# GNN edge attention on one core: the last row of every second chunk fetched one by one by two other engines

## The chip, the cores and the metric

One NeuronCore of a Trainium2 chip runs the whole kernel. The metric is the device time of one execution in microseconds (us), as the median of three runs. The engines are named as in the profile: PE (matrix products), DVE (vector), ACT (scalar and activation), POOL (GpSimd), SP (which here only starts transfers). A "q" behind a name (SPq, ACTq, POOLq) marks what the engine's instruction sequencer does by itself: register arithmetic, waits on semaphores, the start of a DMA.

## The reference, cut to what matters

There are 12500 nodes with 128 features, and 400000 edges, sorted by target `dst`, with random sources `src`. After a layer norm and a ReLU, each node gets `h = x @ W_node.T` in 4 heads of 32. Each edge gets an attention score from its source, its target and its own features, and each node the softmax-weighted sum of its sources' `h`:

```python
h_src = h[src]
att = jnp.sum(jnp.concatenate([h_src, h_tgt, e], axis=-1) * a, axis=-1)
att = jnp.where(att > 0, att, 0.2 * att)
m = jnp.maximum(jax.ops.segment_max(att, tgt, num_segments=num_nodes), 0.0)
ex = jnp.exp(att - m[tgt])
...
h_prime = jax.ops.segment_sum(w[:, :, None] * h_src, tgt, num_segments=num_nodes)
x = x + h_prime
```

What matters for this change is `h[src]`: 400000 rows are fetched by an index that is only known at run time.

## The kernel before

**Start.** The first 140 us or so normalize the nodes and write a table in HBM with one row of 132 floats (528 bytes) for each node: 4 heads of 32 values and the head's source score. At the same time POOL gathers pieces of `dst` to find each node's first edge. Then POOL gathers the rows of chunk 0, scatters seeds into HBM (98 scatters), and goes on to chunk 1.

**Main loop.** The sorted edges are cut into 128 runs of 3125, one for each partition. A chunk is 25 successive edges of every run, so there are T = 125 chunks and one step for each. The last chunk is worked in two parts (16 and 9 slots). A slot is one edge of each of the 128 runs. For each chunk:

- SP (`load_chunk`, `load_ids`, `load_feats`, L315 to L365) loads the source indices `src_c`, the targets `dst_c`, the edge features `feat_c` and the seeds `seed_c` of the chunk into one of two buffers. Before chunk t it waits until DVE has done the terms of step t-2. After the loads of chunk t it waits for `dump_ready` of step t-2 and stores that step's results (`store_running`, L357).
- POOL (`gather_chunk`, L435 to L441) waits for `src_c` and issues one indirect DMA for each of the 25 slots (the helper's line is L388). Each brings 128 table rows, one to a partition, into `rows`.
- PE computes the edge scores (L518).
- DVE (`chunk`, L778 to L847) prepares the targets, waits at L816 for the 25 slots of `rows`, and adds their source scores. Then come leaky ReLU, running maximum, exponents from ACT, and two long operations: the product of rows and weights (L842) and the running sum over the run (L771, `sums`).
- ACT (`exps`, `widen`, `empty`) computes the exponents (L580, L581), widens the decay factors (L588), and copies the sums of the step before into `dump` (L596, L597), which releases SP's store.

All per-chunk buffers are double. The loops are unrolled in pairs by the helper `pairwise`: the first steps stand alone, then a hardware loop of two steps a turn. The order on each engine is that of the code, and engines meet only at semaphores. On DVE the rows are awaited so:

```python
dve.wait_ge(rows_in[src_b], 16 * CHUNK * (came + 1))
rows_h = rows[:, src_b, lo:hi, :].rearrange("p c (h w) -> p h w c", h=H)
dve.tensor_tensor(att_t, att_t, rows_h[:, :, HD, :], ALU.add).then_inc(scored, 1)
```

**End.** Runs that share a node are merged, and 98 gathers fetch the last running sum of each node, from which the output is written.

Of the kernel before, what the change touches and what calls it, by code (L numbers as in the profile page):

```python
# [7 lines left out]
I32 = mybir.dt.int32  # L8
ALU = mybir.AluOpType
# [3 lines left out]
P = 128  # L13
# [13 lines left out]
CHUNK = 25  # L27
SLOTS = CHUNK + 1
CUT = 16
GROUP = 7  # L30
OUT_GROUP = 7
# [8 lines left out]
TABS = 4  # L40
# [3 lines left out]
def gnn_kernel(nc, x, src, dst_runs, dst, heads, run_edges, feats, w_node, w_node_t, w_edge, a_cols, out):  # L44
    E, N, D = dst.shape[0] * dst.shape[1], out.shape[0], out.shape[1]
    H = 4
    HD = D // H
    FE = w_edge.shape[1]
    RUN = E // P
    T = RUN // CHUNK  # L50
    STEPS = T + 1
    PAIRS = SLOTS // 2
    KT = N // P
    HW = HD + 1
    W = H * HW
    RW = W + H
    QP, QT = PIECE_PARTS, E // (PIECE_PARTS * PIECE)
    NG, NO = KT // GROUP, KT // OUT_GROUP
    assert E == QP * QT * PIECE and RUN == T * CHUNK and T % 2 == 1 and N == KT * P and KT % (2 * GROUP) == 0


    table = nc.dram_tensor("table", (N, W), F32).ap()
# [14 lines left out]
    with ExitStack() as ctx:  # L77
        def sb(name, shape, dt=F32):
            return ctx.enter_context(nc.sbuf_tensor(name, shape, dt))

        def sem(name):
            return ctx.enter_context(nc.semaphore(name))
# [75 lines left out]
        rows = sb("rows", [P, 2, CHUNK, W])  # L158
        keep = sb("keep", [P, H, SLOTS])
        seed_s = sb("seed_s", [P, H, SLOTS])  # L160
# [49 lines left out]
        def pair(name):  # L210
            return [sem(f"{name}{b}") for b in range(2)]
# [26 lines left out]
            sem("summed"))  # L238
        dump_ready, dumped = sem("dump_ready"), pair("dumped")
        gmax_diag, gmax_spread, tail_max, tail_scale, tail_scaled, tail_sums, tail_row_in, merged_ready, merged_out = (  # L240
            sem("gmax_diag"), sem("gmax_spread"), sem("tail_max"), sem("tail_scale"), sem("tail_scaled"), sem("tail_sums"),
# [11 lines left out]

        def pairwise(eng, n, step, lagging=None, lag=1, more=0, after=0):

            def both(t, b, before):
                step(t, b, before)  # L260
                if lagging and not (isinstance(t, int) and t < lag):
                    if lag == 1:
                        lagging(t - 1, 1 - b, before if b else before - 1)
                    else:
                        lagging(t - 2, b, before - 1)

            peeled = 2 + n % 2 + more
            for t in range(peeled):
                both(t, t % 2, t // 2)
            with eng.Fori(0, (n - after - peeled) // 2) as j:  # L270
                for i in range(2):
                    both(peeled + 2 * j + i, (peeled + i) % 2, (peeled + i) // 2 + j)
            for t in range(n - after, n):
                both(t, t % 2, t // 2)
            if lagging:
                for t in range(n - lag, n):
                    lagging(t, t % 2, t // 2)

# [26 lines left out]
        def _(sp):  # L305
# [18 lines left out]
            for b in range(2):  # L324
                load_ids(b, b)


# [17 lines left out]
            sp.dma_start(first_edge_v, fe_i[:, :]).then_inc(first_out, 16)  # L345

            sp.wait_ge(run_seed_in, 16)
            for b in range(2):
# [3 lines left out]

            def store_running(t, b, before):
# [6 lines left out]
            def load_chunk(t, b, before):  # L360
# [6 lines left out]
            pairwise(sp, T, load_chunk, store_running, lag=2)  # L367
            store_running(T, T % 2, T // 2)


# [15 lines left out]
        def _(pool):  # L386
            def gather(to, rows_of, idx):
                return pool.indirect_dma_start(to, None, rows_of, bass.IndirectOffsetOnAxis(ap=idx, axis=0))  # L388
# [44 lines left out]

            def gather_chunk(t, b, before):
# [5 lines left out]
                for c in range(CUT if last else CHUNK, CHUNK):  # L440
                    gather(rows[:, b, c, :], table, src_c[:, b, c:c + 1]).then_inc(end_in, 16)  # L441

            def gather_and_seed(t, b, before):
                gather_chunk(t, b, before)
                if isinstance(t, int) and t == 0:
                    place_seeds()

            pairwise(pool, T, gather_and_seed, after=2)


# [81 lines left out]
        def _(act):  # L532
# [42 lines left out]
            pairwise(act, NG, stage_seeds)  # L575

            def exps(t, b):
# [12 lines left out]

            def empty(t, b, before):
# [7 lines left out]
            def weights(t, b, before):  # L599
                exps(t, b)  # L600
                widen(t, b)

            pairwise(act, STEPS, weights, empty, after=2)

# [15 lines left out]
        def _(dve):  # L620
            step = 0
# [121 lines left out]
            step = 0  # L743
# [28 lines left out]

            def chunk(t, b, before):
                lo, hi = slots_of(t)
                n = hi - lo
                slots = n + 1
                part = isinstance(t, int) and t == T
                src_b = (T - 1) % 2 if part else b  # L778
# [30 lines left out]
                if part:  # L809
                    dve.wait_ge(end_in, 16 * (CHUNK - CUT))  # L810
                elif n < CHUNK:
                    dve.wait_ge(rows_in[src_b], 16 * (CHUNK * came + CUT))
                else:
                    dve.wait_ge(rows_in[src_b], 16 * CHUNK * (came + 1))
                rows_h = rows[:, src_b, lo:hi, :].rearrange("p c (h w) -> p h w c", h=H)
                dve.tensor_tensor(att_t, att_t, rows_h[:, :, HD, :], ALU.add).then_inc(scored, 1)  # L816
                dve.wait_ge(scored, t + 1)
# [14 lines left out]

                dve.memset(rows_h[:, :, HD, :], 1.0)
                dve.wait_ge(exps_ready, t + 1)

# [5 lines left out]
                dve.tensor_copy(terms_t[:, :, :, 0], sums_old[:, :, :, old])  # L841
                dve.tensor_tensor(terms_t[:, :, :, 1:slots], rows_h, share_t[:, :, None, :].to_broadcast([P, H, HW, n]), ALU.mult).then_inc(terms_ready, 1)  # L842

# [4 lines left out]

            pairwise(dve, STEPS, chunk, after=2)
            at_end = CHUNK - CUT  # L850
# [104 lines left out]
```

## Time and profile before

| | |
|---|---|
| median of 3 runs | 4347.11 us (4345.38 to 4350.40) |
| profiled execution | 4349.26 us, of it 4347.5 us span |
| start up to the end of chunk 0's gathers and of the scatters | about 299 us |
| main loop | 299 to about 4182 us |
| merge and output | about 165 us |
| POOL busy | 3257.6 us, 75% of the span |
| DVE, ACT, PE busy | 2324.4, 1298.1, 781.7 us |

POOL's busy share is that of its DMA instructions alone; what it idles between two of them has a releaser of its own in the list of waits. A wait says who released an engine, not that the wait cost time: the question is always which wait ends last in a step. The chain of waits follows the work back from the last instruction, and it may change over to a chain that ends at the same moment.

### The profile page before, as it was taken

The numbers are of one execution on the slowest core, as the hardware profiler recorded it, in microseconds if no ns is written. First come the engines' busy times: TensorE is split into PE (matmuls) and PEld (weight loads), VectorE is DVE, ScalarE is ACT, GpSimd is POOL, SyncE is SP. The second block draws the span as 40 slices with busy tenths as digits, with TensorE's granted clock in tenths as the row PEclk, the third lists the DMA queues.
The fourth block names the chain that finished last, engine by engine and source line by source line (L and its number), as shares of the span: only waits on it lengthen the run. The fifth ranks groups of instructions, "written<-read, shape, count | busy, mean of one in ns | idle before, by whom it ended". The sixth has DMA issues, their size and how long they took to land.

```text
span 4347.5 us, 19395 instructions
## 1 busy us (share of the span) xinstructions
PE 781.7 (18%) x3576; PEld 763.9 (18%) x3576; DVE 2324.4 (53%) x2930; ACT 1298.1 (30%) x927; POOL 3257.6 (75%) x3435
## 2 busy tenths in 40 slices
PE   4101212121212121111112121212121211111110
PEld 4101212121212121111112121212121211111110
DVE  7115555555646465555555555556464655555553
ACT  3203333232323232323232333323232323232320
POOL 6777777777777777777777777777777777777757
PEclk8555555555555555555555555555555555555555
DMA  6414444444444444444444444444444444444444
GB/s 190 142 24 128 152 128 151 129 146 134 142 138 138 142 133 148 128 152 128 152 128 152 127 152 128 147 133 143 137 140 141 135 145 128 152 127 152 128 140 141
DMA packets 224224, 597.83 MB, mean 138 GB/s; under 512 B 118529, under 2 KB 131329, under 8 KB 207569
## 3 DMA queue, kind: packets, MB, share of 16 engines
q1 hardware_dynamic: 113104, 366.56, 23.2%
q0 software_dynamic: 111104, 231.13, 20.4%
q14 instruction: 13, 0.10, 0.0%
q8 instruction: 3, 0.05, 0.0%
HBM read 359.85 MB, written 237.57 MB: 137 GB/s over the span
## 4 chain that ended last, share of the span: by engine, by line
POOL 52%; issue 22%; DMA 11%; ACT 8%; DVE 5%; PE 1%; SPq 1%; POOLq 0%; ACTq 0%; DVEq 0%
POOL rows L388 48%; DMA src_c<-in_src 7%; ACT dump L596 7%; DMA rows<-table,src_c 3%; POOL seeds L391 2%; POOL dump L388 1%; PE banks L482 1%; DMA dump<-running,last_idx 1%; DVE xn L715 1%; SPq L357 0%; PE banks L475 0%; DVE top L771 0%; DVE att L816 0%; ACT expd L580 0%; DVE expd L836 0%
## 5 line engine op out<-in xcount | busy, mean ns | idle before, releaser
L388 POOL DMA_INDIRECT rows<-table,src_c x3125 | 2960.7, 947 | 955.9 <-issue 935.1
L518 PE MATMUL banks<-wscore,feat_c 128*128 128x8 f32 x3250 | 714.5, 362 | 3314.8 <-DVE banks L842 3292.5
L518 PEld LDWEIGHTS banks<-wscore,feat_c 128*128 128x128 f32 x3250 | 702.7, 331 | 3326.8 <-DVE banks L842 3133.8
L771 DVE TENSOR_TENSOR_SCAN sums<-fade_w,banks 128x3432 f32<-128x3432 f32 (+1 forms) x126 | 913.4, 7249 | 4.3
L816 DVE TENSOR_TENSOR att<-att,rows 128x100 f32<-128x100 f32 (+1 forms) x126 | 43.7, 347 | 1601.3 <-DMA rows<-table,src_c 1601.2
L580 ACT ACTIVATE expd<-expo 128x100 f32<-128x100 f32 (+1 forms) x126 | 36.0, 286 | 2606.7 <-DVE expo L831 2606.7
L596 ACT ACTIVATE dump<-sums 128x3300 f32<-128x3300 f32 (+1 forms) x126 | 773.9, 6142 | 0.3 <-DVE sums L771 0.3
L842 DVE TENSOR_TENSOR banks<-rows,banks 128x3300 f32<-128x3300 f32 (+1 forms) x126 | 765.2, 6073 | 0.0
L588 ACT ACTIVATE fade_w<-fade 128x3432 f32<-128x3432 f32 (+1 forms) x126 | 383.4, 3043 | 83.4 <-DVE fade L838 83.4
L388 POOL DMA_INDIRECT dump<-running,last_idx x98 | 100.6, 1027 | 31.7 <-issue 27.4
L391 POOL DMA_INDIRECT seeds<-seed_val,seed_idx x98 | 95.2, 971 | 29.9 <-issue 29.9
L799 DVE COPY seed_s<-tgt_s 128x4 f32<-128x4 f32 x126 | 20.9, 166 | 136.4 <-DMA seed_c<-seeds 136.4
L388 POOL DMA_INDIRECT dump<-in_dst,piece_i x56 | 53.5, 955 | 26.3 <-issue 15.8
L841 DVE COPY banks<-sums 128x132 f32<-128x132 f32 x126 | 52.0, 413 | 12.9
L836 DVE SCALAR_TENSOR_TENSOR expd<-expo,expd 128x100 f32<-128x100 f32 (+1 forms) x126 | 33.1, 262 | 39.7 <-ACT banks L581 39.7
L771 DVE TENSOR_TENSOR_SCAN top<-keep,att_s 128x104 f32<-128x104 f32 (+1 forms) x126 | 47.0, 373 | 10.0
L388 POOL DMA_INDIRECT sums<-in_dst,piece_i x42 | 40.0, 953 | 12.8 <-issue 12.8
L771 DVE TENSOR_TENSOR_SCAN tgt_s<-keep,seed_s 128x104 f32<-128x104 f32 (+1 forms) x126 | 47.0, 373 | 4.3
L597 ACT ACTIVATE dump<-top 128x100 f32<-128x100 f32 (+1 forms) x126 | 48.9, 388 | 0.0
L885 DVE COPY fin_top<-dump 128x28 f32<-128x28 f32 x14 | 2.5, 182 | 82.9 <-DMA dump<-running,last_idx 82.9
L614 ACT ACTIVATE d<-fin_top 128x28 f32<-128x28 f32 x14 | 3.2, 226 | 131.0 <-DVE fin_top L885 131.0
L572 ACT ACTIVATE seed_idx<-seed_at 128x7 int32 (+1 forms) x14 | 2.9, 207 | 130.2 <-DMA seeds<-seed_val,seed_idx 111.6
(140 smaller groups left out, 740.8 us busy)
## 6 DMA issues: line engine op xcount, KB each, us to landing
running<-dump SPq DMA_DIRECT2D x124, 1700.0 KB, 6.5
feat_c<-in_feats SPq DMA_DIRECT2D x125, 832.0 KB, 7.9
rows<-table,src_c POOLq DMA_INDIRECT x3125, 2.5
rows<-in_x SPq DMA_DIRECT2D x21, 448.0 KB, 3.9
table<-tab SPq DMA_DIRECT2D x14, 462.0 KB, 4.9
out<-fade_w SPq DMA_DIRECT2D x14, 448.0 KB, 4.6
seeds<-blank SPq DMA_DIRECT2D x5, 1250.0 KB, 12.7
seed_c<-seeds SPq DMA_DIRECT2D x125, 50.0 KB, 7.6
```

What stands on the lines that cost most here:

```text
L388: return pool.indirect_dma_start(to, None, rows_of, bass.IndirectOffsetOnAxis(ap=idx, axis=0))
L391: return pool.indirect_dma_start(rows_of, bass.IndirectOffsetOnAxis(ap=idx, axis=0), values, None)
L482: last = pe.matmul(banks[:, 4 + i // 3, (i % 3) * RW:(i % 3 + 1) * RW], ht[:, g % 2, i * P:(i + 1) * P], wc[:, :], start=True, stop=True)
L518: last = pe.matmul(banks[:, 7, SCORES + i * 2 * H:SCORES + (i + 1) * 2 * H], feat_c[:, b, i, :], wscore[:, :, :].rearrange("p a h -> p (a ...
L588: act.activation(narrow4(fade_w[:, b, :, :, :], slots), narrow(fade[:, b, :, :], slots)[:, :, None, :].to_broadcast([P, H, HW, slots]), AC ...
L596: act.activation(dump[:, b, 0:hi - lo, 0:W].rearrange("p c (h w) -> p h w c", h=H), narrow4(sums[:, b, :, :, :], slots)[:, :, :, 1:slots], ...
L597: act.activation(dump[:, b, 0:hi - lo, W:RW].rearrange("p c h -> p h c"), narrow(top[:, b, :, :], slots)[:, :, 1:slots], ACT.Copy).then_in ...
L715: last = dve.tensor_scalar(xn[:, g % 2, i, :], x_all[g % 2][:, (g // 2 * GROUP + i) * D:(g // 2 * GROUP + i + 1) * D], mv[:, g, i, 0:1], r ...
L771: return dve.tensor_tensor_scan(dst_ap, factors, plus, 0.0, ALU.mult, combine)
L816: dve.tensor_tensor(att_t, att_t, rows_h[:, :, HD, :], ALU.add).then_inc(scored, 1)
L841: dve.tensor_copy(terms_t[:, :, :, 0], sums_old[:, :, :, old])
L842: dve.tensor_tensor(terms_t[:, :, :, 1:slots], rows_h, share_t[:, :, None, :].to_broadcast([P, H, HW, n]), ALU.mult).then_inc(terms_ready, 1)
```

## The change

In every odd chunk (1, 3, ..., 123: 62 of them) POOL gathers only slots 0 to 23. The 128 rows of slot 24 come into a buffer of their own, `own` (128 partitions, 2 buffers, 132 floats), by 128 separate DMAs of one row each. Their indices are loaded by SP into `own_i` (one partition, 128 integers, double), from there 32 at a time into registers of the issuing engine, and each DMA takes its table row from a register. The 128 rows are four parts of 32. SP fetches part 0 in its step 2k and part 1 in its step 2k+1, behind the loads of the chunk and ahead of the wait for the dump; ACT fetches parts 2 and 3 in the two steps before that chunk's, behind `empty`. For chunk 1 SP fetches all four parts before the main loop. DVE waits for the four parts at the place where it waits for `rows`, and treats the slot in three small instructions of its own: the score added, the ones set, the product. Since `own` alternates with every second chunk, the loops are unrolled by four (`fourwise`).

```diff
+BY_SP = 32
+BY_ACT = 32
+AT_ONCE = 32
...
+            def load_own_ids(o, b):
+                with nc.allow_non_contiguous_dma("one index of each run"):
+                    sp.dma_start(own_i[:, b, :], src[:, bass.ds(o * (2 * CHUNK) + 2 * CHUNK - 1, 1)].rearrange("p o -> o p")).then_inc(own_ids_in, 16)
...
+            def fetch(part, at, size, b):
+                _, picked = nc.values_load_multi_w_load_instructions(
+                    own_i[0:1, b, at:at + size], engines=(mybir.EngineType.SP,), min_val=0, max_val=N - 1,
...
+                for i in range(size):
+                    sp.dma_start(own[at + i:at + i + 1, b, :], table[bass.ds(picked[i], 1), :]).then_inc(own_in[part][b], 16)
...
+            sp.wait_ge(own_ids_in, 32)
+            sp.sem_inc(sp_past, 1)
+            for part in range(len(PARTS)):
+                fetch_part(part, 0)
+
             sp.wait_ge(run_seed_in, 16)
...
+            def load_and_fetch(t, b, before, r, turn):
+                load_chunk(t, b, before, r, turn)
+                if isinstance(t, int) and not 2 <= t < 2 * OWN:
+                    return
+                sp.wait_ge(own_ids_in, 16 * (before + 1))
+                sp.sem_inc(sp_past, 1)
+                fetch_part(b, r // 2)
+                if b and not (isinstance(t, int) and t >= 2 * OWN - 1):
+                    load_own_ids(before + 1, 1 - r // 2)
...
-                for c in range(CUT if last else CHUNK):
+                for c in range(CUT if last else CHUNK - b):
                     gather(rows[:, b, c, :], table, src_c[:, b, c:c + 1]).then_inc(rows_in[b], 16)
...
+            def empty_and_fetch(t, b, before, r, turn):
+                empty(t, b, before, r, turn)
+                if not (isinstance(t, int) and t >= 2 * OWN - 2):
+                    act.wait_ge(own_ids_in, 16 * (before + 2))
+                    act.sem_inc(act_past, 1)
+                    fetch_part(2 + b, 1 - r // 2)
...
+                if own_b is not None:
+                    own_h = own[:, own_b, :].rearrange("p (h w) -> p h w", h=H)
+                    for part, (first, end) in enumerate(PARTS):
+                        dve.wait_ge(own_in[part][own_b], 16 * (end - first) * (turn + 1))
+                    dve.tensor_tensor(att_t[:, :, g:n], att_t[:, :, g:n], own_h[:, :, HD:HW], ALU.add)
...
+                if own_b is not None:
+                    dve.tensor_tensor(terms_t[:, :, :, n], own_h, share_t[:, :, g:n].to_broadcast([P, H, HW]), ALU.mult)
```

How the instructions stand, first on SP in the main loop. Before, from one `running` store to the next (L270 is the loop, an ISA row is register arithmetic for the DMA behind it):

```order
L357 DMA running<-dump 128x3400
L316 ISA
L316 DMA src_c<-in_src 128x25
L317 DMA dst_c<-in_dst_runs 128x26
L320 ISA
L320 DMA feat_c<-in_feats 128x1664
L365 ISA
L365 DMA seed_c<-seeds 128x100
L357 ISA
L357 DMA running<-dump 128x3400
```

Of the change, an odd step in the same loop (L330, L331, L338, L403, L395 are the old L316, L317, L320, L365, L357; L371 is one row's fetch):

```order
L403 DMA seed_c<-seeds 128x100
L409 ISA
L367 TENSOR_LOAD own_i
L371 ISA
L371 DMA own<-table 1x132
...
L335 ISA
L335 DMA own_i<-in_src 1x128x1
L395 ISA
L395 DMA running<-dump 128x3400
```

Between the loads of a chunk and the next store there now stand one register load and 32 pairs of arithmetic and DMA (one pair is shown), and in odd steps the load of the next indices.

On ACT, before, the second half of the main loop:

```order
L580 ACTIVATE expd<-expo 128x100
L581 ACTIVATE banks<-expo 128x100
L588 ACTIVATE fade_w<-fade 128x3432
L252 ISA
L596 ACTIVATE dump<-sums 128x132x25
L597 ACTIVATE dump<-top 128x4x25
L270 REGISTER_ALU
L270 COMPARE_AND_BRANCH
```

Of the change, a step of its loop, from the widening to the next exponents:

```order
L645 ACTIVATE fade_w<-fade 128x3432
...
L653 ACTIVATE dump<-sums 128x132x25
L654 ACTIVATE dump<-top 128x4x25
...
L628 TENSOR_LOAD own_i
L632 ISA
L632 DMA own<-table 1x132
...
L636 REGISTER_ALU
L637 ACTIVATE expd<-expo 128x100
```

The 32 fetches of a step stand behind both copies into `dump` and ahead of the next step's exponents. On POOL the loop's gathers go from 25 and 25 to 24, 49 (25 and 24) and 25.

## Rows read from the trace of the kernel before

**Rows 1.** The page: groups (busy, mean ns | idle, releaser), and a DMA's us to landing.

```profile
L388 POOL DMA_INDIRECT rows<-table,src_c x3125 | 2960.7, 947 | 955.9 <-issue 935.1
...
L816 DVE TENSOR_TENSOR att<-att,rows 128x100 f32<-128x100 f32 (+1 forms) x126 | 43.7, 347 | 1601.3 <-DMA rows<-table,src_c 1601.2
...
L841 DVE COPY banks<-sums 128x132 f32<-128x132 f32 x126 | 52.0, 413 | 12.9
...
rows<-table,src_c POOLq DMA_INDIRECT x3125, 2.5
```

**Rows 2.** Timeline, middle of the loop: start us, us, engine, what [idle <-releaser].

```profile
1990.92 0.35 DVE L816 TENSOR_TENSOR att<-att,rows 128x100 f32<-128x100 f32 x1 [12.95 <-DMA rows<-table,src_c]
...
1993.08 0.29 ACT L580 ACTIVATE expd<-expo 128x100 f32<-128x100 f32 x1 [20.93 <-DVE expo L831]
...
2003.83 0.35 SPq L357 DMA_DIRECT2D running<-dump  x1
2004.39 0.33 SPq L316 DMA_DIRECT2D src_c<-in_src  x1
...
2004.82 1.02 SPq L317 DMA_DIRECT2D dst_c<-in_dst_runs  x1
...
2006.03 1.17 SPq L320 DMA_DIRECT2D feat_c<-in_feats  x1
...
2007.39 1.32 SPq L365 DMA_DIRECT2D seed_c<-seeds  x1
...
2019.72 0.95 POOL L388 DMA_INDIRECT rows<-table,src_c  x1 [0.30 <-issue]
```

**Rows 3.** The same view, one step on.

```profile
2020.98 0.95 POOL L388 DMA_INDIRECT rows<-table,src_c  x1 [0.30 <-issue]
...
2022.27 0.33 DVE L816 TENSOR_TENSOR att<-att,rows 128x100 f32<-128x100 f32 x1 [13.05 <-DMA rows<-table,src_c]
...
2034.88 0.35 SPq L357 DMA_DIRECT2D running<-dump  x1
```

**Rows 4.** Chain of waits, ACT: start us, us, what.

```profile
1994.43 0.04 ACTq L579
...
1997.18 6.18 ACT dump L596
2003.37 0.19 ACT dump L597
...
2003.57 0.06 SPq L357
```

**Rows 5.** Chain of waits, SP and what its transfer brings.

```profile
2004.25 0.05 SPq L316
...
2004.33 0.03 SPq L316
...
2004.39 6.38 DMA src_c<-in_src
...
2010.80 0.02 POOLq L436
```

**Rows 6.** Single lines of SP: duration ns min/median/max, first and last start.

```profile
L317 SPq DMA_DIRECT2D dst_c<-in_dst_runs x125: 434/1032/1293, 13.2 to 4134.1; - x125
...
L343 SPq DMA_DIRECT2D fe<-fe x1: 772/772/772, 147.3 to 147.3; - x1
```

**Rows 7.** Timeline before the main loop, SP.

```profile
165.06 0.34 SPq L345 DMA_DIRECT2D first_edge<-fe_i  x1
...
298.82 0.34 SPq L350 DMA_DIRECT2D seeds<-run_seed  x1
...
312.98 0.33 SPq L316 DMA_DIRECT2D src_c<-in_src  x1
...
313.35 0.43 SPq L317 DMA_DIRECT2D dst_c<-in_dst_runs  x1
313.82 0.43 SPq L320 DMA_DIRECT2D feat_c<-in_feats  x1
```

More of the change, by code:

```diff
@@ L239, in gnn_kernel @@
         dump_ready, dumped = sem("dump_ready"), pair("dumped")
+        own_ids_in, own_in, sp_past, act_past = sem("own_ids_in"), [pair(f"own_in{part}_") for part in range(len(PARTS))], sem("sp_past"), sem("act_past")
         gmax_diag, gmax_spread, tail_max, tail_scale, tail_scaled, tail_sums, tail_row_in, merged_ready, merged_out = (
@@ L252, in at_least, with pairwise, both, fourwise @@
                 eng.wait_ge(s, value)
-        def pairwise(eng, n, step, lagging=None, lag=1, more=0, after=0):
-            def both(t, b, before):
-                step(t, b, before)
+        def pairwise(eng, n, step, lagging=None, lag=1, after=0, period=2):
+            def both(t, r, turn):
+                step(t, r, turn)
                 if lagging and not (isinstance(t, int) and t < lag):
[L262 to L267, printed above, removed]
+                    lagging(t - lag, (r - lag) % period, turn if r >= lag else turn - 1)
+            peeled = period + (n - after) % period
             for t in range(peeled):
[L269 to L272, printed above, removed]
+                both(t, t % period, t // period)
+            with eng.Fori(0, (n - after - peeled) // period) as j:
+                for i in range(period):
+                    both(peeled + period * j + i, (peeled + i) % period, (peeled + i) // period + j)
             for t in range(n - after, n):
-                both(t, t % 2, t // 2)
+                both(t, t % period, t // period)
             if lagging:
                 for t in range(n - lag, n):
-                    lagging(t, t % 2, t // 2)
+                    lagging(t, t % period, t // period)
+        def fourwise(eng, n, step, lagging=None, lag=1, after=0):
+            def halved_turn(what):
+                return lambda t, r, turn: what(t, r % 2, 2 * turn + r // 2, r, turn)
+            pairwise(eng, n, halved_turn(step), lagging and halved_turn(lagging), lag, after, 4)
         assert NG % 2 == 0
@@ L345, in _, with fetch_part @@
             sp.dma_start(first_edge_v, fe_i[:, :]).then_inc(first_out, 16)
+            def fetch(part, at, size, b):
+                _, picked = nc.values_load_multi_w_load_instructions(
+                    own_i[0:1, b, at:at + size], engines=(mybir.EngineType.SP,), min_val=0, max_val=N - 1,
+                    skip_runtime_bounds_check_because="src holds node numbers, as for the gathers")
+                for i in range(size):
+                    sp.dma_start(own[at + i:at + i + 1, b, :], table[bass.ds(picked[i], 1), :]).then_inc(own_in[part][b], 16)
+            def fetch_part(part, b):
+                lo, hi = PARTS[part]
+                for at in range(lo, hi, AT_ONCE):
+                    fetch(part, at, min(AT_ONCE, hi - at), b)
+            for i in range(TABS):
+                sp.wait_ge(table_out[i], 16 * len(range(i, NG, TABS)))
+            sp.wait_ge(own_ids_in, 32)
+            sp.sem_inc(sp_past, 1)
+            for part in range(len(PARTS)):
+                fetch_part(part, 0)
             sp.wait_ge(run_seed_in, 16)
@@ L437, in gather_chunk, with gather_and_seed @@
                 last = isinstance(t, int) and t == T - 1
-                for c in range(CUT if last else CHUNK):
+                for c in range(CUT if last else CHUNK - b):
                     gather(rows[:, b, c, :], table, src_c[:, b, c:c + 1]).then_inc(rows_in[b], 16)
[L440 to L444, printed above, removed]
+                if last:
+                    for c in range(CUT, CHUNK):
+                        gather(rows[:, b, c, :], table, src_c[:, b, c:c + 1]).then_inc(end_in, 16)
+            def gather_and_seed(t, b, before, r, turn):
+                gather_chunk(t, b, before, r, turn)
                 if isinstance(t, int) and t == 0:
                     place_seeds()
-            pairwise(pool, T, gather_and_seed, after=2)
+            fourwise(pool, T, gather_and_seed, after=2)
             pool.wait_ge(dumped[0], 16 * ((STEPS + 1) // 2))
@@ L575, in _, with fetch_part @@
             pairwise(act, NG, stage_seeds)
+            def fetch_part(part, b):
+                lo, hi = PARTS[part]
+                _, picked = nc.values_load_multi_w_load_instructions(
+                    own_i[0:1, b, lo:hi], engines=(mybir.EngineType.Activation,), min_val=0, max_val=N - 1,
+                    skip_runtime_bounds_check_because="src holds node numbers, as for the gathers")
+                for i in range(hi - lo):
+                    act.dma_start(own[lo + i:lo + i + 1, b, :], table[bass.ds(picked[i], 1), :]).then_inc(own_in[part][b], 16)
             def exps(t, b):
```

38 lines of the change are left out of this document (25 added, 13 removed).

## The prediction

> **What bounds the kernel now.** I read the page first: POOL is the busiest engine, 3125 gathers into `rows` of 947 ns, with 955.9 us of idle time between them put down to "issue", and DVE idles 1601.3 us at L816 for those rows [rows 1]. So DVE waits for POOL. (2960.7 + 955.9) / 3125 = 1.253 us a gather; the timeline shows the same rhythm, a gather at 2019.72 and the next at 2020.98, though a chunk ends between them [rows 2, 3]. A step of 25 gathers is 25 x 1.252 = 31.3 us.
>
> Does POOL ever wait for its indices? In the chain of waits `src_c` is issued at 2004.39 and lands 6.38 us later, and POOL's sequencer passes its wait for it at 2010.80 [rows 5]. But the last gather of the chunk at work only starts at 2019.72 and the next chunk's first at 2020.98 [rows 2, 3]: the sequencer stood eight gathers ahead of the engine. The indices come 10.2 us before they are needed. That slack matters below. The loop behind it: rows of a step arrive (L816, 1990.92), ACT empties the step before, SP stores and loads (2003.83 to 2008.71), `src_c` lands at 2010.8, POOL could start.
>
> **What is removed.** 62 odd chunks lose one gather each: 62 x 1.252 = 77.6 us, all on the path that sets the end, since POOL goes from gather to gather without a wait. An odd step then takes 24 x 1.252 = 30.05 us, and the mean of a pair is 30.7.
>
> **What is added on SP.** Each step gets one register load and 32 DMAs of one row. The nearest rows for one DMA with register arithmetic are `src_c`'s: arithmetic 0.05 at 2004.25, a move 0.03 at 2004.33, the DMA 0.33 at 2004.39 [rows 2, 5]. From the end of one DMA to the start of the next with arithmetic between them it is 0.19 us (2004.82 + 1.02 = 2005.84 to 2006.03) [rows 2]. That makes 0.33 + 0.19 = 0.52 us a row. Below it, 0.37 is the distance of two plain DMAs without arithmetic (312.98 to 313.35) [rows 7]. Above it, the 127-partition copy L343 took 0.77 (with the 0.19: 0.96), and L317 behind the large store has a median of 1.03 (1.22 with it) [rows 6]. I take 0.52, since L317 takes 0.43 where no large transfer stands ahead of it (313.35) [rows 7]: the long ones wait for 1.7 MB of the store, and a row of 528 bytes leaves nothing to wait for. The register load of 32 integers is in no row. At least it is 0.05 us, one register instruction; above, 32 of those and one trip to memory of 2.5 us as a gather's landing [rows 1], 4.1 us. I take 2, in between.
>
> A fetch of 32 rows: 32 x 0.52 + 2 = 18.6 us (13.8 to 39 and more by the ends). SP's step: 5.1 us for store and loads (2003.57 to 2007.39 + 1.32) [rows 2, 4], 18.6 for the fetch, 0.3 as the mean of the index load: 24.1 of 30.7 us. Before, SP sat idle from 2008.71 to 2034.6 [rows 2, 3]; that idle time hides the fetch. Behind the fetch in SP's queue is the store of the dump and behind that the next `src_c`. SP would have to be over 30.7 a step, that is 0.73 us a row, before these slip step by step.
>
> **What is added on ACT.** The same 18.6 us, behind `empty`. What matters is whether they start when the copies end or when they are queued. The chain shows the sequencer at L579, which stands behind L596 and L597 in the order, at 1994.43, though L596 only starts at 1997.18 and L597 at 2003.37 [rows 4]. So the sequencer runs ahead of the two copies, and the fetch should start at about 1994.5. The Trainium skill, "Perfetto Trace Analysis", section "DVE / Act Engine Instruction", says that such an instruction goes into a wait queue and the sequencer then takes the next. ACT's sequencer needs 1.4 us from the exponents (1993.08) to there, with the fetch 20.0 of 30.7 us. The next exponents come at 1993.08 + 31.3 = 2024.4; the fetch ends at 2013.1. Part 3 of an odd chunk is fetched in just this window and must have landed when DVE reads it: 2013.1 + 2.5 = 2015.6 against 2022.27 - 1.25 = 2021.0. It fits by 5.4 us, and 10.2 us of slack to POOL's indices lie behind.
>
> **What is added on DVE and elsewhere.** Three small instructions in odd steps: a product over 128x132 like L841 (0.41 us) [rows 1], two over 128x4 that are smaller still: under 1 us in a step with 13 us of idle time [rows 2]. I cost them at nothing; they would count in full, 62 x 1 = 62 us at most, only if DVE's idle time were gone. The four waits on DVE put the rest of its step behind SP and ACT; POOL does not wait for that within the 10.2 us.
>
> **Before the loop** SP fetches 128 rows: 128 x 0.52 + 4 x 2 = 75 us, between its last store at 165.06 and the wait that ends at 298.82 for the seeds [rows 7]: 133 us are there. It stays hidden up to 0.98 us a row.
>
> **Sum.** 4349.3 - 77.6 + 0 = 4271.7 for the profiled execution. That one is 2.2 us over the median of the three runs, 4347.1, so I forecast 4270 for the median, a ratio of 0.982.
>
> **A page on the register load.** No row has its price. The Trainium skill, "Runtime: NRT & Kernel Launch", says a register load from HBM costs about 200 ns a register even in bulk. Here it is from the core's own memory, which no run so far shows; by it 32 registers are 6.4 us (an estimate), SP's step 28.5 and ACT's 24.4: still hidden. By "DMA: Bandwidth & Descriptors", section "Latency and other measured facts", the floor is about 0.6 us, and SP's step 22.7.
>
> **Rivals.**
>
> *A, a row costs SP more than 0.73 us.* Then SP is the bound, and each step lasts what SP needs. For it: L343's 0.77 for a copy of odd shape; against it: all 128-partition DMAs without a large one ahead take 0.33 to 0.43 [rows 2, 7]. At 0.80 us a row: 5.1 + 0.3 + 2 + 25.6 = 33.0, 1.7 over today's 31.3, over 122 steps (the number that fetch) 207 us more: 4560. At L343's 0.96 it is 38.1: 5180. SP's store and next loads would come late, and POOL would wait for `src_c`. Slower; chance 0.15.
>
> *B, SP and ACT can't start DMAs at the same time.* The rows show that a DMA waits for the one ahead (L317's 1.02 behind store and `src_c`, 0.43 without) [rows 2, 7]; if that holds across engines, ACT's fetch stands still during SP's 5.1 us, and where both fetch, each row takes 2 x 0.333 = 0.67 instead of 0.52, at most 32 x 0.15 = 4.7 us more each. With the dear register load (+ 2.1) ACT's step is 20.0 + 5.1 + 4.7 + 2.1 = 31.9, SP's 30.9. The step is ACT's: 0.6 over today's, 122 x 0.6 = 73, so 4420. It decides only where all of this comes together: with the load at 2 us ACT is at 29.8 and the forecast stands. The same page on DMA, section "Queues, rings and completion order", says that SP and ACT have no descriptor generator of their own. Chance 0.08.
>
> *C, ACT starts the DMAs only after its copies* (2003.55 instead of 1994.47). Then its step is 10.5 + 18.6 = 29.1, part 3 lands at 2024.7, 3.7 us late for DVE, which the 10.2 us take up: still 4270. But ACT is the bound from (30.7 - 10.5 - 2) / 32 = 0.57 us a row; at 0.62 its step is 32.3, 1.0 over: 4470. Against it: the sequencer's lead [rows 4]. Chance of that price 0.05.
>
> *D, the gather was not the bound*: the loop over `src_c` is what lasts 62.6 us for two steps and the time stays at 4347. Against it: POOL passes the wait 10.2 us early. The same time would come if transfers of 64 rows a step slowed `src_c` from 6.4 to over 16 us. Chance 0.05.
>
> *E, partly hidden*: SP or ACT need between 30.7 and 31.2 us. 4290 to 4338; chance 0.05.
>
> **How the numbers follow.** Forecast 0.62 (4264 to 4290, its own range: 3 us less by the gathers' spread, 20 us more for single steps at loop ends that run over), A 0.15, B 0.08, C 0.05, D 0.05, E 0.05. The range is to hold 8 in 10: forecast, E, D, B and C are 0.85, which reaches from 4262 to 4475; A alone is left out. About 0.2% is what a measurement of this kernel can tell from no change. Faster: forecast, E and a small part of B, 0.69. Same: 0.06. Slower: A, C and most of B, 0.25.
>
> **What would show it.** In the changed kernel's profile: gathers of `rows` down to 3063 with the same 947 ns and 0.30 us between them; the fetches of a step on SP 0.5 us apart, and SP idle some 6 us before each store; ACT's first fetch of a step starting before its copies into `dump` have ended; DVE's wait in odd steps still for `rows` and not for `own`; POOL's wait for `src_c` passed several gathers early. Wrong would be: POOL idle at a chunk's start, released by `src_c`; SP without idle time; the exponents released by ACT's own queue.

## The result, and the profile after

The change runs in 4271.47 us (4270.68 to 4272.29), beside 4347.85 for the kernel before on the same chip: a ratio of 0.9824 (0.9807 to 0.9841). The forecast was 4270. The profiled execution has a span of 4269.3 us against 4347.5, 78.2 us less, where the sum had 77.6.

The page of the changed kernel, its span and the groups that answer to [rows 1]. L436 is the gather's line now, L889 the waiting addition of the slots from `rows`, L888 that of the slot from `own`:

```profile
span 4269.3 us, 43889 instructions
...
L436 POOL DMA_INDIRECT rows<-table,src_c x3063 | 2900.6, 947 | 939.4 <-issue 914.3
...
L889 DVE TENSOR_TENSOR att<-att,rows 128x100 f32<-128x100 f32 (+1 forms) x126 | 42.8, 339 | 779.3 <-DMA rows<-table,src_c 779.2
L888 DVE TENSOR_TENSOR att<-att,own 128x4 f32<-128x4 f32 x62 | 10.9, 175 | 736.6 <-DMA rows<-table,src_c 736.6
```

There are 3063 gathers of 947 ns, and their idle time is still put down to "issue": (2900.6 + 939.4) / 3063 = 1.254 us each, as before. 62 x 1.254 = 77.7 us. The whole gain is the gathers that are gone.

What DVE and POOL wait for (engine, line, releaser, us in total, times, longest):

```profile
DVE att L889 <- DMA rows<-table,src_c: 779.2, 62, 13.1
DVE att L888 <- DMA rows<-table,src_c: 736.6, 62, 12.3
...
POOL rows L436 <- DMA src_c<-in_src: 20.1, 66, 0.3
```

DVE waits in odd steps too for `rows`, not for `own`: L888 only stands first behind the same wait. POOL's longest wait for `src_c` is 0.3 us, the gap it has between any two gathers. So neither the single rows nor the later indices hold anything up.

SP's side of the timeline of the change, one step and the start of the next, answering to [rows 2, 3]:

```profile
2032.79 0.40 SPq L395 DMA_DIRECT2D running<-dump  x1
2033.39 0.37 SPq L330 DMA_DIRECT2D src_c<-in_src  x1
...
2040.24 13.36 SPq L371 DMA_DIRECT2D own<-table  x32
2063.07 0.38 SPq L395 DMA_DIRECT2D running<-dump  x1
2069.60 0.35 SPq L330 DMA_DIRECT2D src_c<-in_src  x1
```

A step has 32 single-row DMAs in 13.36 us, 0.42 us each, behind a register load. From 2040.24 + 13.36 = 2053.60 to 2063.07 SP sits idle. Then something that the prediction did not have: from the store's end at 2063.45 to `src_c` at 2069.60 it takes 6.1 us, where in the step before it took 0.2 (2032.79 + 0.40 to 2033.39). That is the return to the start of the loop, every fourth step. It eats into the 10.2 us of slack of the indices and no further. The return alone is not what is dear: e1 below has the same loop of four steps without the fetches, and its return takes 0.55 us (2060.32 + 0.35 to 2061.22):

```profile
2060.32 0.35 SPq L393 DMA_DIRECT2D running<-dump  x1
2061.22 0.33 SPq L330 DMA_DIRECT2D src_c<-in_src  x1
```

ACT's side:

```profile
2025.79 0.45 ACTq L632 DMA_DIRECT2D own<-table  x1
2026.27 6.19 ACT L653 ACTIVATE dump<-sums 128x3300 f32<-128x3300 f32 x1
2026.40 6.05 ACTq L632 DMA_DIRECT2D own<-table  x16
...
2032.60 7.85 ACTq L632 DMA_DIRECT2D own<-table  x15
2052.52 0.29 ACT L637 ACTIVATE expd<-expo 128x100 f32<-128x100 f32 x1 [19.89 <-DVE expo L904]
```

The first single-row DMA starts at 2025.79, before the copy L653 starts at 2026.27, 17 of them are out before the copies end at 2032.6, and the last ends at 2040.45, 12 us before the next exponents. The sequencer's lead, read in the kernel before from one register instruction [rows 4], holds for DMAs too.

The prices (line, instruction, count, duration in ns min/median/max, first and last start):

```profile
L367 SPq TENSOR_LOAD <-own_i x126: 2032/2151/2794, 166.0 to 4031.4; - x126
...
L371 SPq DMA_DIRECT2D own<-table x4032: 219/225/322, 168.3 to 4047.0; - x192
...
L628 ACTq TENSOR_LOAD <-own_i x122: 2117/2147/2223, 335.4 to 4048.1; - x122
...
L632 ACTq DMA_DIRECT2D own<-table x3904: 213/213/1233, 337.7 to 4064.8; - x196
```

And the same line of ACT in the 4.3 us in which SP issues its large transfers:

```profile
L632 ACTq DMA_DIRECT2D own<-table x6: 213/605/1002, 2033.7 to 2037.9; - x6
```

There the DMA takes 605 ns in the median instead of 213. So ACT's DMAs are slowed while SP starts its large transfers, which was one half of rival B's mechanism. ACT's 32 rows take 14.7 us here (2025.79 to 2040.45) and 12.2 where SP's loads are not beside them (e3 below), so it costs ACT some 2.5 us, which its 12 idle ones cover. By the Trainium skill, "DMA: Bandwidth & Descriptors", section "Queues, rings and completion order", neither engine has a descriptor generator of its own; this row is in line with that, though it does not show where the two meet. The other half of rival B, that two fetches side by side slow each other, is not there: in e7 below ACT starts 16 rows in 5.75 us, 0.37 from one to the next, while SP starts rows of its own.

Two of the change's DMA queues (packets, MB, share of 16 engines): ACT's, and the one that brings code:

```profile
q10 hardware_dynamic: 7808, 2.08, 0.3%
q14 instruction: 369, 3.02, 0.2%
```

7808 packets for ACT's 3904 rows are two for each row, so a row is one piece of data and one of signal. Code is 369 packets and 3.02 MB, where it was 13 and 0.10 before (14 packets in e1 and e5, which have the loop of four steps but no fetches).

### The profile page after: what moved, and what is told of

The parts are those of the page before. It is cut to its first block, busy times and chain, and to the rows that moved or that the text cites. A ratio compares the mean times of both kernels' runs of the same rounds, so it can differ in the third digit from the quotient of the medians.

```text
span 4269.3 us, 43889 instructions
## 1 busy us (share of the span) xinstructions
PE 782.6 (18%) x3576; PEld 764.7 (18%) x3576; DVE 2329.2 (55%) x3116; ACT 1297.7 (30%) x927; POOL 3196.0 (75%) x3373
## 3 DMA queue, kind: packets, MB, share of 16 engines
q10 hardware_dynamic: 7808, 2.08, 0.3%
q14 instruction: 369, 3.02, 0.2%
## 4 chain that ended last, share of the span: by engine, by line
POOL 50%; issue 23%; DMA 11%; ACTq 8%; DVE 4%; SPq 3%; ACT 1%; PE 1%; POOLq 0%; DVEq 0%
POOL rows L436 45%; DMA src_c<-in_src 7%; ACTq L632 5%; DMA rows<-table,src_c 3%; ACTq L628 2%; POOL seeds L439 2%; POOL dump L436 2%; SPq L371 1%; SPq L395 1%; DMA dump<-running,last_idx 1%; POOL sums L436 0%; DVE top L837 0%; PE banks L531 0%; ACT dump L654 0%; DVE att L889 0%
## 5 line engine op out<-in xcount | busy, mean ns | idle before, releaser
L436 POOL DMA_INDIRECT rows<-table,src_c x3063 | 2900.6, 947 | 939.4 <-issue 914.3
L653 ACT ACTIVATE dump<-sums 128x3300 f32<-128x3300 f32 (+1 forms) x126 | 773.5, 6139 | 0.3 <-DVE sums L837 0.3
L919 DVE TENSOR_TENSOR banks<-rows,banks 128x3300 f32<-128x3300 f32 (+1 forms) x126 | 751.5, 5964 | 0.0
L889 DVE TENSOR_TENSOR att<-att,rows 128x100 f32<-128x100 f32 (+1 forms) x126 | 42.8, 339 | 779.3 <-DMA rows<-table,src_c 779.2
L888 DVE TENSOR_TENSOR att<-att,own 128x4 f32<-128x4 f32 x62 | 10.9, 175 | 736.6 <-DMA rows<-table,src_c 736.6
L436 POOL DMA_INDIRECT dump<-running,last_idx x98 | 99.4, 1014 | 31.7 <-issue 28.4
L436 POOL DMA_INDIRECT dump<-in_dst,piece_i x56 | 53.4, 954 | 26.4 <-issue 15.9
L436 POOL DMA_INDIRECT sums<-in_dst,piece_i x42 | 39.9, 950 | 12.8 <-issue 12.8
```

Source lines behind the costliest of these rows:

```text
L889: dve.tensor_tensor(att_t[:, :, 0:g], att_t[:, :, 0:g], rows_h[:, :, HD, :], ALU.add).then_inc(scored, 1)
L919: dve.tensor_tensor(terms_t[:, :, :, 1:g + 1], rows_h, share_t[:, :, None, 0:g].to_broadcast([P, H, HW, g]), ALU.mult).then_inc(terms_read ...
```

## The experiments

All ratios are against the kernel before, run beside the kernel on the same chip, with a 95% interval.

| run | what differs | us | ratio |
|---|---|---|---|
| change | | 4271.5 | 0.9824 (0.9807 to 0.9841) |
| e6 | the change, run again beside e5, e7 and e8 | 4263.4 | 0.9810 (0.9796 to 0.9823) |
| e1 | 24 gathers, no fetches | 4266.3 | 0.9819 (0.9802 to 0.9835) |
| e2 | fetches, and 25 gathers | 4341.1 | 0.9989 (0.9980 to 0.9999) |
| e5 | only the loops by four | 4343.8 | 0.9996 (0.9987 to 1.0005) |
| e9 | change, SP's loop written out | 4263.1 | 0.9806 (0.9790 to 0.9822) |
| e3 | ACT fetches after its copies | 4472.8 | 1.0292 (1.0275 to 1.0309) |
| e10 | 48 rows a step on SP, 16 on ACT | 4275.9 | 0.9835 (0.9819 to 0.9851) |
| e11 | 56 and 8 | 4682.9 | 1.0773 (1.0755 to 1.0791) |
| e12 | 56 and 8, SP's loop written out | 4547.3 | 1.0460 (1.0442 to 1.0477) |
| e4 | single rows in 3 of 4 chunks, 48 rows a step on SP, 48 on ACT | 4304.3 | 0.9904 (0.9888 to 0.9921) |
| e8 | the same, 45 and 51 | 4503.8 | 1.0363 (1.0347 to 1.0379) |
| e7 | as e4, SP's loop written out | 4224.9 | 0.9721 (0.9706 to 0.9736) |

### Where the gain is: e1, e2, e5, e6

e1 takes the fetches away and keeps the 24 gathers, so slot 24 of the odd chunks is computed from zeros (the same `return` stands in ACT's `fetch_part`):

```diff
             def fetch_part(part, b):
-                lo, hi = PARTS[part]
-                for at in range(lo, hi, AT_ONCE):
-                    fetch(part, at, min(AT_ONCE, hi - at), b)
+                return
...
-                    for part, (first, end) in enumerate(PARTS):
-                        dve.wait_ge(own_in[part][own_b], 16 * (end - first) * (turn + 1))
```

> Leaves out the 128 single-row fetches of the odd chunks (and DVE's waits for them): slot 24 of odd chunks is computed from zeros. POOL gathers 24 and 25 slots as in the change. Theory (the fetches are wholly hidden and the gain is the 62 gathers alone): the same time as the change, 4271 us, within 3 us. Rival (the fetches cost something that the prediction did not see, a contention of DMA or of code loading, and the gathers are worth more than 1.25 us each): faster than the change, below 4265 us.

e2 keeps the fetches and gives POOL its 25th gather back:

```diff
-                for c in range(CUT if last else CHUNK - b):
+                for c in range(CUT if last else CHUNK):
...
-                    dve.wait_ge(rows_in[src_b], 16 * g * (came + 1))
+                    dve.wait_ge(rows_in[src_b], 16 * CHUNK * (came + 1))
```

> The fetches stay as in the change, but POOL gathers all 25 slots in odd chunks too (slot 24 is gathered and not used). Theory (only the removed gathers count, the fetches lie in idle time): the time of the kernel before, 4348 us, within 4 us. Rival (part of the gain comes from something else, such as the loop unrolled by four): below 4340 us; a cost of the fetches would show as more than 4352 us.

Both ran on one chip, beside 4346.1 before. Without the fetches the missing gathers bring 79.8 us (4346.1 to 4266.3). With the fetches in both, from e2 to e6 below, they bring 0.9989 - 0.9810 = 1.79% of 4346, 78 us. The fetches alone (e2) cost nothing. That is the forecast's account. The chain of waits of the change has ACT's sequencer at 8%, which looks like a cost; e1, which has none of ACT's fetches, is not faster than the change by more than the intervals allow, so it is a chain that ends at the same moment. Both runs came out between the theory and the rival that were written down for them: e1 2 us under its 4268, e2 3 us under its 4344. e2 is 5 us under before, a little more than its interval allows for no change, so I held the unrolling against before:

```diff
-            pairwise(sp, T, load_chunk, store_running, lag=2)
+            fourwise(sp, T, load_and_fetch, store_running, lag=2, after=2)
```

(and so on ACT, DVE and POOL, with 25 gathers and without fetches)

> The kernel before with only the loops unrolled by four instead of two: 25 gathers in every chunk, no single-row fetches. The run with fetches and all 25 gathers came out 5 us (0.1%) under the kernel before. Theory (the unrolling takes nothing from the path, since POOL goes from gather to gather): the time of before, ratio 1.000, within 0.1%. Rival (the unrolling is worth those 5 us, and the gathers taken off are worth less than 77.6 us): ratio 0.9985 to 0.999.

> The change itself, on one chip with the unrolled kernel, to hold it against before without a difference between chips. Theory: 0.9824 of before, 4270 us. Against the run without fetches (0.9819) a cost of the fetches of 0 to 5 us.

The unrolling is worth nothing that can be measured (0.9996). The change itself is at 0.9810 here, e1 was at 0.9819 in its own set of runs: with the fetches it is not slower than without. e2 and e6 come out some 4 us better than the count of gathers says, which is 0.1%. POOL's gathers in those traces have means of 945 instead of 947 ns; 2 ns x 3100 are 6 us, so that is the size of it, but what makes a gather 2 ns shorter no run tells.

### How the fetch on ACT is hidden: e3

```diff
                 if not (isinstance(t, int) and t >= 2 * OWN - 2):
+                    act.wait_ge(dump_ready, t + 1)
                     act.wait_ge(own_ids_in, 16 * (before + 2))
```

> ACT waits for the end of its copies into the dump buffer before it fetches, so that its sequencer can't run ahead of them (rival C of the prediction made true). ACT's fetch should then start some 9 us later in its step. With the 16.5 us that a fetch takes on ACT its step is 10.5 + 16.5 = 27 us of 30.7, and part 3 lands at about 2001.3 + 16.5 + 2.5 = 2020.3 on the clock of the change's trace, close to DVE's need at 2021.5. Theory (there was room without the run-ahead): 4271 us, within 3 us. Rival (the run-ahead is what hides the fetch): over 4290 us, with DVE released by own instead of rows.

4472.8 us: 201 us over the change and 3% slower than before, for one wait. Waits of e3:

```profile
ACT expd L637 <- issue: 1156.9, 60, 21.2
DVE att L889 <- DMA own<-table: 1017.4, 61, 17.3
...
POOL rows L436 <- DMA src_c<-in_src: 227.2, 76, 5.3
```

DVE now waits for `own` in odd steps (16.7 us each time). In 60 others ACT's exponents wait for "issue", that is, for ACT's own sequencer. The chain of waits in two steps:

```profile
2031.82 0.19 ACT dump L654
...
2032.18 5.36 ACTq L628
...
2063.28 5.08 ACTq L628
...
2080.53 4.97 DMA own<-table
...
2085.63 0.17 DVE att L889
```

The copies end at 2032.01, and the register load then takes 5.36 us (5.24 in the median of 122), not 2.15. Each time it starts as SP's store of 1.7 MB goes out, which waits for the same copies. The load at 2032.18 meets that store alone, since SP's next transfer goes out at 2039.78 there, and the one at 2063.28 (5.08 us) has SP's four loads behind the store; so it goes with the store. SP's own register loads, which start 4 to 6 us behind it, take 2.4 us in the median in this run. Behind ACT's load stand 12.2 us of rows, and in odd steps 4.97 us from the last row's issue until it has landed, where I had put a gather's 2.5. (SP's large transfers were issued 12 us before that; why the row takes twice a gather's time is not shown.) So ACT's step is 10.5 + 5.4 + 0.2 + 12.2 = 28.3 us, and there come 2.7 us from the fetch's end (2049.9) to the exponents at 2052.63 in steps at ACT's return, or 5.0 for the landing and 2.2 of DVE's work up to the exponents: 31.0 and 35.1 for the two steps, over the 30.7 that there are. Without ACT's return they are 28.1 and 34.7. The four steps together last 129 us (2052.63 to 2181.82) in place of 122.8, and (129 - 122.8) x 30.5 = 190 of the 201 us. The place (the sequencer's lead) was right and decides over 200 us; my expectation of 4271 for this run was wrong by three terms that all come from being late: the load, the landing and ACT's return (2.5 us without work before the exponents at 2052.63).

### Where SP's cover ends: e10, e11, e12, e9

e10, e11 and e12 change two numbers, and in e12 and e9 SP's loop is written out; that is all that e9 changes. e12's edit in part:

```diff
-BY_SP = 32
-BY_ACT = 32
+BY_SP = 56
+BY_ACT = 8
```

```diff
-            fourwise(sp, T, load_and_fetch, store_running, lag=2, after=2)
+            for t in range(T):
+                load_and_fetch(t, t % 2, t // 2, t % 4, t // 4)
+                if t >= 2:
+                    store_running(t - 2, t % 2, t // 2 - 1)
...
```

> The change with 48 rows a step on SP and 16 on ACT, looped: the fetch on SP lasts 48 x 0.418 + 3.3 = 23.4 us, SP's step 5.1 + 0.35 + 23.4 = 28.8. The prediction's point from which SP is the bound is a step of 30.7. By the prediction's sum alone: still hidden, 4263 to 4271. With the return (6.1 us, up to 9 where SP comes late) four steps are 121.4 to 124.3 against 122.8 for POOL: 4265 to 4310 us.

> 56 rows a step on SP, 8 on ACT, looped: fetch 56 x 0.418 + 3.8 = 27.2 us, SP's step 32.65. Rival A of the prediction made true. By its rule (step of SP without the return): 32.65 against 31.3 before, 122 x 1.35 over 4345, 4510 us. With 8 us for each return: 138.6 us for four steps against 125.2 before, 30.5 x 13.4 over 4345: 4750 us.

> As the run with 56 and 8 rows, SP's main loop written out in full, so without a return. Theory (rows, register loads and returns add up on SP): 4510 us, some 240 under the looped one. Rival (the return is not the cause of what is over): the time of the looped one.

> The change with SP's main loop written out in full, nothing else. In the change SP's return to the start of its loop costs 6.1 us every fourth step, against 10 us of idle time before its store. Theory (the return is hidden in the change): 4263 to 4271 us, ratio 0.981 to 0.982. Rival (part of it counts already): below 0.980.

48 rows a step are the edge: 4275.9, which is 12.8 us (0.3%) over e9 on the same chip, and SP's sequencer has 59% of its chain. 56 rows make SP the bound. e12, SP (timeline), and the first line of its chain by engine:

```profile
2065.67 0.42 SPq L330 DMA_DIRECT2D src_c<-in_src  x1
...
2097.73 0.55 SPq L335 DMA_DIRECT2D own_i<-in_src  x1
2098.34 0.58 SPq L395 DMA_DIRECT2D running<-dump  x1
2098.97 0.43 SPq L330 DMA_DIRECT2D src_c<-in_src  x1
```

```profile
SPq 69%; issue 22%; POOL 4%; DVE 2%; PE 1%; DMA 1%; ACT 0%; POOLq 0%; DVEq 0%; ACTq 0%
```

No idle time is left: the store goes out right behind the index load. A step is 2098.97 - 2065.67 = 33.3 us, 33.1 in the mean of four (2032.85 to 2165.21). By rival A's way of reckoning that is (33.1 - 31.3) x 122 = 220 over before: 4567; measured 4547. Some 10 of the 20 us between them are the slack of the indices, which has to be used up first (an estimate). I had expected 4510, from a step of 32.65. e11, looped:

```profile
2084.19 0.35 SPq L330 DMA_DIRECT2D src_c<-in_src  x1
...
2116.40 0.38 SPq L395 DMA_DIRECT2D running<-dump  x1
2123.41 0.36 SPq L330 DMA_DIRECT2D src_c<-in_src  x1
```

A step of 2123.41 - 2084.19 = 39.2 us where the loop returns, 6.6 us of it between the store's end and `src_c` (2116.40 + 0.38 to 2123.41). The loop has 29 turns and so 28 such returns, and 135.6 us between the two kernels are 4.8 us each. I had expected 8, from e4, and with it 4750 us, or 4510 without a return; 4683 is neither. The kernel pays the return only in part. In the trace the transfers behind `src_c` at the return are issued in 0.37, 0.33 and 0.33 us, where otherwise some take over 1; that this is the rest of it is argued, not shown.

In the change itself the return costs nothing that can be measured: e9 is at 0.9806, where e6 is at 0.9810.

### A version that beats both: e4, e8, e7

With 0.42 us a row there was room for more. e4 fetches slot 24 in three of four chunks, 48 rows a step by each engine, from three buffers:

```diff
+    BY_SP_AT = {0: ((0, 0, 0, 48),), 1: ((0, 0, 48, 64), (1, 0, 0, 32)), 2: ((1, 0, 32, 64), (2, 0, 0, 16)), 3: ((2, 0, 16, 64),)}
+    BY_ACT_AT = {1: ((0, 1, 64, 112),), 2: ((0, 1, 112, 128), (1, 1, 64, 96)), 3: ((1, 1, 96, 128), (2, 1, 64, 80)), 0: ((2, 0, 80, 128),)}
...
-                for c in range(CUT if last else CHUNK - b):
+                for c in range(CUT if last else CHUNK - (r > 0)):
```

> Slot 24 is fetched row by row in three of four chunks (93 instead of 62), 48 rows a step by SP and 48 by ACT in place of 32 and 32. By the prices of the change's trace (row 0.418 us, register load 67 ns a register) SP's step is 5.1 + 0.5 + 48 x 0.418 + 3.2 = 28.9 us, ACT's 1.4 + 20.1 + 3.2 and about 3 for its DMAs that meet SP's large ones = 27.7 us, both under the mean step of 24.25 x 1.252 = 30.4 us. Theory (POOL stays the bound): 31 more gathers off, 4271.5 - 31 x 1.252 = 4233 us. Rival (the two engines share one generator of descriptors, and where both fetch a row takes 2 x 0.22 and more): SP's step goes over 30.4 and the time stays over 4245 us, up to the 4271 of the change.

4304.3: 33 us slower than the change with 31 gathers less. The chain by engine, and SP's timeline at a return:

```profile
SPq 58%; issue 27%; POOL 9%; DVE 2%; DMA 2%; PE 1%; ACTq 0%; ACT 0%; POOLq 0%; DVEq 0%
```

```profile
1960.95 0.40 SPq L395 DMA_DIRECT2D running<-dump  x1
1961.55 0.37 SPq L329 DMA_DIRECT2D src_c<-in_src  x1
...
1990.82 0.40 SPq L395 DMA_DIRECT2D running<-dump  x1
1999.35 0.36 SPq L329 DMA_DIRECT2D src_c<-in_src  x1
```

SP is the bound. Its step without a return fits (1961.55 to 1990.82 is 29.3 us), but from the store's end at 1991.22 to `src_c` it takes 8.1 us at the return, and 9.2 at the next. Four steps are 124.8 us (1999.35 to 2124.19, the next return's `src_c`), against POOL's 121.4. Neither of my theories had that: it was not the sharing of DMA starts.

e8 gives SP 45 rows a step and ACT 51. Against e4 (a part is buffer, turns ahead, first row, end):

```diff
-    BY_SP_AT = {0: ((0, 0, 0, 48),), 1: ((0, 0, 48, 64), (1, 0, 0, 32)), 2: ((1, 0, 32, 64), (2, 0, 0, 16)), 3: ((2, 0, 16, 64),)}
-    BY_ACT_AT = {1: ((0, 1, 64, 112),), 2: ((0, 1, 112, 128), (1, 1, 64, 96)), 3: ((1, 1, 96, 128), (2, 1, 64, 80)), 0: ((2, 0, 80, 128),)}
+    BY_SP_AT = {0: ((0, 0, 0, 45),), 1: ((0, 0, 45, 60), (1, 0, 0, 30)), 2: ((1, 0, 30, 60), (2, 0, 0, 15)), 3: ((2, 0, 15, 60),)}
+    BY_ACT_AT = {1: ((0, 1, 60, 111),), 2: ((0, 1, 111, 128), (1, 1, 60, 94)), 3: ((1, 1, 94, 128), (2, 1, 60, 77)), 0: ((2, 0, 77, 128),)}
```

> Single rows in three of four chunks, looped, with 45 rows a step on SP and 51 on ACT instead of 48 and 48. SP's four steps were 124.8 us (31.2 each) with POOL's at 121.4. 12 rows less in four steps are 12 x (0.418 + 0.067) = 5.8 us less: 119.0, under POOL's 121.4. ACT: 1.4 + 51 x 0.418 + 3.7 + 2 to 3 = 28.9 and once in four steps 2.6 for its own return: under 30.4. Theory: POOL is the bound again, 4233 to 4240 us. Rival (ACT becomes the bound in place of SP, or the slack to the indices is used up at each return): 4250 to 4300 us.

4503.8, a miss of 260 us. ACT's wait in e8, and the chain by engine:

```profile
ACT expd L644 <- issue: 2126.3, 94, 27.9
```

```profile
SPq 55%; issue 23%; ACTq 11%; POOL 5%; DVE 2%; PE 1%; DMA 1%; ACT 1%; POOLq 0%; DVEq 0%
```

ACT's exponents wait for its own sequencer 94 times, 22.6 us on average, and SP is on the chain too. The reason is in the register loads. Four of them, each of 32 integers; in this order they begin at integer 77 and 60 of `own_i` on ACT, and at 15 and 0 on SP:

```profile
L635 ACTq TENSOR_LOAD <-own_i x1: 6976/6976/6976, 2029.9 to 2029.9; - x1
L635 ACTq TENSOR_LOAD <-own_i x1: 2146/2146/2146, 2067.9 to 2067.9; - x1
L372 SPq TENSOR_LOAD <-own_i x1: 6933/6933/6933, 2049.9 to 2049.9; - x1
L372 SPq TENSOR_LOAD <-own_i x1: 2175/2175/2175, 2089.8 to 2089.8; - x1
```

This goes by the place where a load begins. All through the loop, on both engines, the loads of 13 registers and more that begin at 0, 32, 60 or 92 are quick (67 to 75 ns a register for 30 or 32 of them; one alone took 5.6 us, started with SP's store as in e3), and those that begin at 15, 30, 45, 47, 77, 94, 109 or 111 are slow (215 to 220 ns for 30 or 32). The quick ones are the multiples of four, and every load of the other kernels begins at a multiple of eight. In four steps it is 13.0 us more on SP (four slow loads against as long ones that are quick) and 14.4 on ACT. The 119.0 us that I had expected for SP become 132; the trace has 131.7 (ACT's load from 94 at 1996.4 and again at 2128.1). Against POOL's 121.4, 10.3 x 29 turns are 299 us, and e8 is 279 over e7. So the size of the miss is that of the loads, not of the rows that e8 moves from SP to ACT. It is read from one kernel's trace; a run whose parts begin at multiples of four, which would settle it, was not made. It is not e3's effect, where the slow loads begin at 64 and 96.

e7 is e4 with SP's loop written out as in e12:

> The kernel with single rows in three of four chunks (48 rows a step on SP and on ACT, 4304 us), with SP's main loop written out in full, so that SP never branches back. In the looped version the trace shows 8.3 to 9.5 us between the store at the end of SP's loop and the first load at its start, where other steps have 0.2, and SP is on the chain of waits. Theory (this return to the loop's start, every fourth step, is what makes SP the bound): without it SP's step is 28.9 us of 30.4, POOL is the bound, 4271.5 - 31 x 1.252 = 4233 us, within 4 us. Rival (SP is over its step by the rows themselves, through the shared start of DMAs): 4260 to 4305 us, SP without idle time before its stores.

4224.9 us, ratio 0.9721 (0.9706 to 0.9736), the fastest of all. Chain by engine, and SP's timeline, with one line of ACT's in its place:

```profile
POOL 48%; issue 21%; DMA 13%; ACTq 7%; DVE 5%; SPq 4%; PE 1%; ACT 1%; POOLq 0%; DVEq 0%
```

```profile
2015.74 0.36 SPq L395 DMA_DIRECT2D running<-dump  x1
2016.15 0.44 SPq L329 DMA_DIRECT2D src_c<-in_src  x1
...
2023.89 21.18 SPq L371 DMA_DIRECT2D own<-table  x48
2039.51 5.75 ACTq L639 DMA_DIRECT2D own<-table  x16
...
2045.71 0.36 SPq L395 DMA_DIRECT2D running<-dump  x1
```

SP goes from the store to `src_c` in 0.05 us (2015.74 + 0.36 to 2016.15). POOL is the bound again. Against e6 on the same chip it is 38.4 us less, for 31 gathers: 1.24 us each. The 8 us under the 4233 that I had expected are those of the change itself in this set of runs (4263.4 in place of 4271.5).

## Why the prediction was right

- **The gain** was sized right: 77.6 us forecast, 78.2 measured in the spans, and e1, e2 and e6 show that it is the gathers. The terms that were off lay in idle time, so they could not move it.
- **The price of a row**: 0.52 us taken, 0.42 measured on SP and 0.38 on ACT (e3). The row I took (`src_c`, 0.33 for the DMA) has 128 partitions; a single row's DMA takes 0.22. The upper bound from L343 (0.77) was far off. The range "13.8 to 39" for a fetch is not the sum of its own ends: its low end keeps the register load at 2 us and its high end leaves it out; by the ends it is 11.9 to 43.1.
- **The register load**: 2 us taken as the middle of bounds, 2.15 measured, 67 ns a register. That is so only for a load that begins at a multiple of four integers (in e8 the others took 6.9 to 7.0) and does not start with SP's store (5.2 in e3). The Trainium skill, "Runtime: NRT & Kernel Launch", section "Instruction fetch mechanics", gives 200 ns a register for loads from HBM; for this one, from the core's own memory, the trace has a third of that.
- **ACT's early start**: right, and it carries more than I gave it. Rival C was put at "still 4270" at 0.52 us a row; e3 shows 4473, though the row was cheaper than that. What failed there is the landing (2.5 taken, 5.0 measured), the load (2 taken, 5.2 measured) and ACT's return, which had no term. That the prediction also names 4470 for rival C is luck: it stands there for rows of 0.62 us.
- **Rival A's point**: a fetch that brings SP over 30.7 us a step. e10, at it by the sum with the return, costs 0.3%; e12 at 33.1 gives 4547 where the reckoning says 4567.
- **Missing term**: the return of SP's four-step loop, 6.1 us each. It was hidden by 10.2 us of slack, so the forecast holds, but the margin of 6.6 us a step that the prediction gave SP was not all there. In e4 this term alone turned 31 saved gathers into a loss (e7 takes it away and has the gain).
- **Rival B's** mechanism is there by half (605 ns instead of 213 on ACT beside SP's large transfers, nothing where both fetch rows) and was rightly given a small chance.
- **Rival D** falls with e1 and e2.

## What to carry to other kernels

Where one engine issues transfer after transfer without a wait, its work can be given to engines that sit idle, even in a form that needs 128 instructions in place of one; what counts is the time in which the giving engine's queue is not needed, and it is used up by every part of the step: issue, register load, landing, and the return of a loop whose code has grown. Work put behind long copies in a queue is cheap only as long as the sequencer may start it before they end; a wait for their end put there cost 200 us. Before more is moved, look for the step at which the loop goes back, since it is the longest. And where indices go into registers in parts, let each part begin at a multiple of four.

## What the runs showed of the hardware that I had not expected

- A loop's return is dear once its code is long: 0.55 us from store to first load at the return of four steps without fetches (e1), 6.1 on SP with 32 rows a step, 8.1 and 9.2 with 48 (e4), but 6.6 with 56 (e11), so that it does not simply grow with the rows; 0.2 in the steps between, and 0.05 with the loop written out. The code queue carried 369 packets instead of 13, and 291 in e9, where SP never goes back. That the time is for bringing in the code is my reading of these; e7 and e12 only show that it is gone when the engine never goes back. The Trainium skill, "Runtime: NRT & Kernel Launch", section "Instruction fetch mechanics", says that a taken branch to code outside the window held by the engine stalls for its fetch; these rows agree.
- A register load of 32 integers from the core's memory takes 2.15 us, 6.9 to 7.0 if it does not begin at a multiple of four integers (e8), and 4.7 to 5.8 if ACT starts it as SP's store of 1.7 MB goes out (e3).
- A DMA of one 528-byte row from a register address occupies its queue for 0.22 us, and from one to the next it is 0.42 us on SP and 0.38 on ACT, also where both fetch at once (e7).
- A single row issued by ACT took 5.0 us to land (e3), twice the 2.5 of a gather.
